# Gate and decay ranks as two accumulated products, an earlier key bonus, 64-column key-value products and another order of the levels

**Profiler page.** The page is one execution under the profiler, slowest core; times in us unless marked ns, Lnnn a source line. Parts: engine busy times, 40 slices in busy tenths (PEclk is TensorE's granted clock), DMA queues, the critical chain, the costliest instruction groups (busy, mean ns, idle before and its releaser), DMA issues. The chain is left out here.

```text
span 295.3 us, 5470 instructions; the slowest of 8 cores (276.5 to 295.3 us)
## 1 busy us (share of the span) xinstructions
PE 260.1 (88%) x2155; PEld 196.4 (67%) x2155; DVE 183.2 (62%) x311; ACT 125.3 (42%) x280; POOL 84.3 (29%) x94
## 2 busy tenths in 40 slices
PE   6898898799999889986897999969999998879486
PEld 2343485689989889955322687857977984735263
DVE  0497468349579767601359858996633264679992
ACT  2463262133624144320744996305653606634241
POOL 3000001748668765330002598200201100000400
PEclk9999958599999979999999799975555899999879
DMA  7999306211111111014000000000000000000001
GB/s 153 321 320 311 96 1 144 53 27 47 36 48 39 44 36 38 28 49 121 1 0 0 0 2 2 2 2 2 2 2 0 2 3 2 1 0 2 0 24 47
DMA packets 8905, 14.84 MB, mean 50 GB/s; under 512 B 1456, under 2 KB 6544, under 8 KB 8880
## 3 DMA queue, kind: packets, MB, share of 16 engines
q1 hardware_dynamic: 6352, 10.95, 12.7%
q0 software_dynamic: 1472, 3.02, 3.4%
q10 hardware_dynamic: 1056, 0.52, 0.6%
HBM read 11.93 MB, written 2.56 MB: 49 GB/s over the span
## 5 line engine op out<-in xcount | busy, mean ns | idle before, releaser
L612 POOL DMA_INDIRECT moe_picked<-moe_rows_dram,moe_token x23 | 25.5, 1109 | 53.5 <-DVE moe_token L702 47.5
L1196 PEld LDWEIGHTS l1a_quad<-l1a_q_pair,l1a_k_pair 128*64 128x64 f32 x768 | 32.7, 182 | 10.6 <-issue 10.6
L1196 PE MATMUL l1a_quad<-l1a_q_pair,l1a_k_pair 128*64 128x32 f32 (+1 forms) x768 | 33.9, 259 | 3.1 <-DVE l1a_k_pair L1569 2.5
L626 POOL DMA_INDIRECT moe_back_dram<-moe_y_rows,moe_dest x23 | 26.8, 1166 | 20.4 <-ACT moe_y_rows L886 16.6
L743 DVE TENSOR_TENSOR moe_h<-moe_b,moe_silu 128x512 f32<-128x512 f32 x23 | 15.7, 683 | 23.9 <-ACT moe_silu L880 8.6
L804 PE MATMUL moe_b<-moe_picked_t,moe_staged 128*128 128x128 f32 x184 | 27.2, 292 | 2.3 <-issue 2.3
L804 PEld LDWEIGHTS moe_b<-moe_picked_t,moe_staged 128*128 128x128 f32 x184 | 24.8, 207 | 3.0 <-issue 2.8
L812 PE MATMUL moe_b<-moe_picked_t,moe_staged 128*128 128x128 f32 x184 | 26.0, 288 | 0.0
L822 PE MATMUL moe_y<-moe_staged_down,moe_h 128*128 128x128 f32 x184 | 24.4, 276 | 0.4 <-issue 0.4
L812 PEld LDWEIGHTS moe_b<-moe_picked_t,moe_staged 128*128 128x128 f32 x184 | 24.1, 204 | 0.0
L822 PEld LDWEIGHTS moe_y<-moe_staged_down,moe_h 128*128 128x128 f32 x184 | 22.5, 193 | 0.6 <-issue 0.6
(11 more groups left out here) (280 smaller groups left out, 512.7 us busy)
## 6 DMA issues: line engine op xcount, KB each, us to landing
moe_weights<-in_moe_weights SPq DMA_DIRECT2D x8, 768.0 KB, 13.6
l_wide<-in_l_wide SPq DMA_DIRECT2D x1, 856.5 KB, 18.5
x<-in_x SPq DMA_DIRECT2D x2, 256.0 KB, 3.9
moe_rows_dram<-moe_rows SPq DMA_DIRECT2D x2, 256.0 KB, 2.5
moe_back<-moe_back_dram SPq DMA_DIRECT2D x2, 256.0 KB, 4.6
moe_back<-moe_back_dram ACTq DMA_DIRECT2D x2, 256.0 KB, 6.5
out_x<-x SPq DMA_DIRECT2D x4, 128.0 KB, 1.7
moe_picked<-moe_rows_dram,moe_token POOLq DMA_INDIRECT x23
```

The source lines that it names most:

```text
L612: pool.indirect_dma_start(out=picked[:, b, :], out_offset=None, in_=rows_dram, in_offset=bass.IndirectOffsetOnAxis(ap=token[:, b:b + 1], a ...
L626: pool.indirect_dma_start(out=back_dram, out_offset=bass.IndirectOffsetOnAxis(ap=dest[:, b:b + 1], axis=0), in_=y_rows[:, b, :], in_offset ...
L1196: last = mm(out[own_square, g, :], keys[:, u, g // H, g % H, own_square], queries(g // H, g % H, n), start=True, stop=True)
```

**Old kernel.**

| | before |
|---|---|
| time, median of 3 executions | 297.39 us (296.5 to 299.06) |
| the profiled execution, its own time | 297.15 us |
| its span, slowest core (core 1) | 295.3 us |
| spans of cores 0 to 7 | 280.0, 295.3, 290.6, 280.0, 292.7, 285.6, 276.5, 288.9 us |
| mean granted TensorE clock, cores 0 to 7 | 0.951, 0.890, 0.918, 0.951, 0.889, 0.910, 0.957, 0.905 |
| busy on core 1 | PE 260.1, DVE 183.2, ACT 125.3, POOL 84.3 us |
| core 1, the 48 q and k products (line 1101) | 168.08 to 179.35 us, 11.27 us |
| core 1, levels 3 to 5 (line 1196) | 196.83 to 228.28 us, 31.5 us |
| core 6, levels 3 to 5 (line 1196) | 187.22 to 209.18 us, 22.0 us |

**Computes.**

```python
def _L1_attn_ref(hidden_states, ...):
    x = hidden_states
    shifted = jnp.pad(x, ((0, 0), (1, 0), (0, 0)))[:, :-1]
    delta = shifted - x
    xl = jnp.tanh((x + delta * xp_mu) @ xp_W1.T)
    ...
    mur, muw, muk, muv, mug = (x5[:, :, i] for i in range(5))
    r = (x + delta * mur) @ r_W.T
    w = jnp.tanh((x + delta * muw) @ w_A.T) @ w_B.T + w_b
    k = (x + delta * muk) @ k_W.T
    v = (x + delta * muv) @ v_W.T
    g = jnp.tanh((x + delta * mug) @ g_A.T) @ g_B.T + g_b
    ...
    w = -jnp.exp(w)
    # scan over t:  o_t = q_t (h + u * k_t v_t);  h = h * exp(w_t) + k_t v_t
    o = rwkv6_scan(r, k, v, w, bonus)
    ...
    o = (o - mu) * jax.lax.rsqrt(var + EPS) * gn_w + gn_b
    o = o * (g * jax.nn.sigmoid(g))
    return o @ o_W.T
```

**Modification.** The decay's and the gate's mixes are dropped; each rank is now two accumulated products, one on the normed `x` and one on `z`. The order of the DVE work around them changes, the gate's rank moves behind level 2 and into bank 1, the key bonus comes ahead of the gate's tanh on ACT, and near products come after level 1 of both sequences. The gate, value and share products come behind a level's products instead of ahead of them, and the share of sequence 1 goes to the end, between the two state products. Each key-value product is split into two with 64 weight columns. One of the two warming products between the decay's steps goes.

```diff
         MIXES, LOWRANK_BANK, HEAD_BANK = [1, 0, 2, 3, 4], [1, 0, 2, 3], [2, 3, 1, 0]
+        MIXED = [0, 2, 3]
         LATE_BANK = {3: 1, 4: 0}
...
             def high(j):
                 for u in range(U):
-                    pool.wait_ge(mix_ready[u], MIXES.index(2 * j) + 1)
+                    pool.wait_ge(mix_ready[u], MIXED.index(2 * j) + 1)
                     nc.gpsimd.tensor_copy(z_parts(u, j, l1_weights.HIGH), z(u, 2 * j)).then_inc(z_high[u], 1)
             def first_totals(u):
...
                 xs = x[:, u * N:(u + 1) * N]
-                pool.wait_ge(q_scaled[u], NL - 1)
+                pool.wait_ge(q_scaled[U - 1], NL - 1)
                 pool.wait_ge(v_and_share_ready[u], NSQ + 1)
...
             def decay_rank(u):
-                pe.wait_ge(mix_ready[u], MIXES.index(1) + 1)
-                mm(bank[u][3][0:LR, :], wA, z(u, 1), start=True, stop=True).then_inc(wA_mm[u], 1)
+                pe.wait_ge(low_ready[u], 2)
+                mm(bank[u][3][0:LR, :], wA, xn[:, u, :], start=True, stop=False)
+                pe.wait_ge(x5_taken[u], MIXES.index(1) + 1)
+                mm(bank[u][3][0:LR, :], wA, z(u, 1), start=False, stop=True).then_inc(wA_mm[u], 1)
             def decay_products(u):
...
             def gate_rank(u):
-                pe.wait_ge(k_first[u], 1)
-                pe.wait_ge(mix_ready[u], 4)
-                mm(bank[u][2][0:LR, :], gA, z(u, 4), start=True, stop=True).then_inc(gA_mm[u], 1)
+                pe.wait_ge(merged[u], 1)
+                mm(bank[u][1][0:LR, :], gA, xn[:, u, :], start=True, stop=False)
+                mm(bank[u][1][0:LR, :], gA, z(u, 4), start=False, stop=True).then_inc(gA_mm[u], 1)
             def gate_product(u):
-                pe.wait_ge(merged[u], 1)
-                mm(bank[u][1], gB, lowrank[:, u, :], start=True, stop=True).then_inc(gB_mm[u], 1)
+                pe.wait_ge(gA_ready[u], 1)
+                mm(bank[u][2], gB, lowrank[:, u, :], start=True, stop=True).then_inc(gB_mm[u], 1)
             def v_products(u):
-                pe.wait_ge(merged[u], 1)
-                pe.wait_ge(mix_ready[u], 5)
+                pe.wait_ge(g_ready[u], 1)
+                pe.wait_ge(mix_ready[u], MIXED.index(3) + 1)
                 for t in range(T):
...
             def near_products(u):
-                pe.wait_ge(gA_ready[u], 1)
                 pe.wait_ge(uq_ready[u], H)
...
                 elif l == 3:
-                    gate_product(u)
                     pe.wait_ge(merged[u], 2)
                 elif l == 4:
-                    v_products(u)
-                    pe.wait_ge(g_ready[u], 1)
+                    pe.wait_ge(gA_ready[u], 1)
                 elif l == 5:
-                    gate_share(u)
                     pe.wait_ge(v_and_share_ready[u], NSQ)
...
                 pe.wait_ge(merged[u], MASKED)
-                pe.wait_ge(v_and_share_ready[u], NSQ + 1)
+                if u == 0:
+                    pe.wait_ge(v_and_share_ready[u], NSQ + 1)
                 for t in range(T):
...
                     for j in range(H):
-                        last = mm(outer_of(u, t, j), kT[:, u, t, j, :], v[:, u, t, j, :].rearrange("p (n v) -> p n v", n=NSQ),
-                                  start=True, stop=True)
+                        for half in range(2):
+                            features = slice(half * DK // 2, (half + 1) * DK // 2)
+                            last = mm(outer_of(u, t, j)[features], kT[:, u, t, j, features],
+                                      v[:, u, t, j, :].rearrange("p (n v) -> p n v", n=NSQ), start=True, stop=True)
                 last.then_inc(kv_mm[u], 1)
             def score_products(u):
...
                 mm(bank[u][3], mean, square[:, u, :], start=True, stop=True).then_inc(var_ready[u], 1)
-            def gate_share(u):
+            def gate_share(u, to):
                 pe.wait_ge(silu_ready[u], 2)
                 pe.wait_ge(merged[u], 3)
-                mm(bank[u][3], oW, g[:, u, :], start=True, stop=True).then_inc(out_mm[u], 1)
+                mm(to, oW, g[:, u, :], start=True, stop=True).then_inc(out_mm[u], 1)
             def output_product(u):
...
                 pe.wait_ge(low_ready[u], 2)
-                for m in MIXES[:3]:
+                x5_product(u, MIXES[0])
+            for u in range(U):
+                for m in MIXES[1:3]:
                     x5_product(u, m)
-            keep_warm(nc, bank[1][3], x[:, 0:N], 1)
             for u in range(U):
...
                 level_products(u, 1)
+            for u in range(U):
+                near_products(u)
+            for u in range(U):
+                level_products(u, 2)
+            for u in range(U):
                 gate_rank(u)
             for u in range(U):
-                near_products(u)
-            for l in range(2, NL):
-                for u in range(U):
-                    level_products(u, l)
+                level_products(u, 3)
+                gate_product(u)
+            for u in range(U):
+                level_products(u, 4)
+                v_products(u)
+            level_products(0, 5)
+            gate_share(0, bank[0][3])
+            level_products(1, 5)
             for u in range(U):
...
             score_products(1)
-            for u in range(U):
-                state_products(u)
+            state_products(0)
+            gate_share(1, bank[0][0])
+            state_products(1)
             for step in (centre_output, output_variance, output_product):
...
             def gate_rank(u):
                 act.wait_ge(gA_mm[u], 1)
-                A(lowrank[:, u, :], bank[u][2][0:LR, :], ACT.Tanh).then_inc(gA_ready[u], 1)
+                A(lowrank[:, u, :], bank[u][1][0:LR, :], ACT.Tanh).then_inc(gA_ready[u], 1)
             def copy_v(u):
...
             def copy_gate(u):
                 act.wait_ge(gB_mm[u], 1)
-                A(g[:, u, :], bank[u][1], ACT.Identity, bias=g_b).then_inc(g_ready[u], 1)
+                A(g[:, u, :], bank[u][2], ACT.Identity, bias=g_b).then_inc(g_ready[u], 1)
             def gate_silu(u):
...
                 A(silu_g[:, u, :], silu_g[:, u, :], ACT.Copy, scale=gn_w).then_inc(silu_ready[u], 1)
-            def copy_share(u):
+            def copy_share(u, of):
                 act.wait_ge(out_mm[u], 1)
-                A(share[:, u, :], bank[u][3], ACT.Copy).then_inc(v_and_share_ready[u], 1)
+                A(share[:, u, :], of, ACT.Copy).then_inc(v_and_share_ready[u], 1)
             def level_copies(u, l):
...
                 last.then_inc(copied[u], 1)
+            def copy_output(u):
+                B = bank[u]
+                act.wait_ge(o_mm[u], 1)
+                A(o[:, u, :].rearrange("p (t n c) -> p n t c", t=T, n=NSQ),
+                  quad[u][:, O_BANK:O_BANK + NSQ, 0:T * SQ].rearrange("p n (t c) -> p n t c", t=T), ACT.Copy).then_inc(o_ready[u], 1)
             def last_functions(u, s):
...
                         A(kT[:, u, t, :, :].rearrange("p h c -> p (h c)"), B[TURN_BANK[t]], ACT.Copy).then_inc(kT_ready[u], 1)
-                elif s == NL + 4:
-                    act.wait_ge(o_mm[u], 1)
-                    A(o[:, u, :].rearrange("p (t n c) -> p n t c", t=T, n=NSQ),
-                      quad[u][:, O_BANK:O_BANK + NSQ, 0:T * SQ].rearrange("p n (t c) -> p n t c", t=T), ACT.Copy).then_inc(o_ready[u], 1)
                 elif s == NL + 5:
...
             for u in range(U):
+                k_bonus(u)
+            for u in range(U):
                 gate_rank(u)
-                k_bonus(u)
             for u in range(U):
...
                 gate_silu(u)
+                copy_v(u)
             nc.scalar.preload_act_table_set(LN_EXP)
             for u in range(U):
-                copy_v(u)
-            for u in range(U):
                 level_copies(u, MASKED)
-            for u in range(U):
-                copy_share(u)
-                level_copies(u, MASKED + 1)
-            in_order(last_functions, LAST_STEPS)
+            level_copies(0, MASKED + 1)
+            copy_share(0, bank[0][3])
+            level_copies(1, MASKED + 1)
+            in_order(last_functions, LAST_STEPS[:1])
+            for u in range(U):
+                copy_output(u)
+                if u == 0:
+                    copy_share(1, bank[0][0])
+            in_order(last_functions, LAST_STEPS[1:])
         @block.vector
         def _(dve):
...
                     STT(z(u, m), x5_bank(u, m), x_bias[:, m:m + 1], delta[:, u, :], ALU.add, ALU.mult).then_inc(x5_taken[u], 1)
-            def mix_of(i, u):
-                m = MIXES[i]
-                dve.wait_ge(x5_taken[u], i + 1)
+            def mix_of(m, u):
+                dve.wait_ge(x5_taken[u], MIXES.index(m) + 1)
                 TT(z(u, m), z(u, m), xn[:, u, :], ALU.add).then_inc(mix_ready[u], 1)
-            def mix(i):
+            def mix(m):
                 for u in range(U):
-                    mix_of(i, u)
+                    mix_of(m, u)
             def low_rank_parts(u):
...
```

(39 more changed lines are left out.)

**Forecast.** The slowest core was taken as bound by a chain hopping between DVE, ACT and PE. Savings of 1.3 + 3 + 1 + 2.9 = 8.2 us, less handovers, gave -7.5 us: 290 us, range 282 to 295.

**Effect.** Faster: a run takes 4.9% less time than it did.

The changed kernel takes 282.12 us (median of 4 executions, 281.34 to 284.79) against 297.08 us (4 executions) before: a ratio of 0.951, 95% interval 0.944 to 0.958. The gain is 15 us, where 7.5 were forecast. The profiled execution took 284.79 us; its slowest core, core 2, has a span of 283.0 us.

A forecast was written before the change was run, and what follows sets the result against it.

The forecast's parts named there:

- a clock that stays up: Levels 3 to 5: denser PE work might keep slow cores at clock 1.0; some 8 us more, 282 us; no chance given.
- the rank would "partly" fill the gap: Ahead of level 3: the gate's rank partly fills the PE gap of 2.46 us; no saving of its own given.
- The front saves 1.3 us: Ahead of the decay rank: two DVE mixes go, added products run mostly before the scaled term is there; about -1.3 us.
- Level 3 starts some 3 us sooner: Middle: DVE mixes go or move and the key bonus ends earlier; third level's products start near 194, not 196.83 us.
- One gate share less in the levels, 1 us: Levels: one gate share leaves the stage, where PE is busy throughout at granted clock 0.50; about -1 us.
- Key-value products in halves, 2.9 us: End: 64-column weights in alternating halves save 1.5 us in each of two batches ahead of the second state scan; -2.9 us.
- Handovers lose some 0.7 us: Between engines: some of the summed 8.2 us is lost to handovers, leaving -7.5 us.
- The other side, a clock that falls earlier, 301 us: Front or levels fall to half clock earlier, the 11.3 us of q and k products double: 301 us; slower given 0.05.

**Why the prediction was right about the direction and wrong about the size.**

**The main cause of the 15 us is TensorE's clock in levels 3 to 5.** In the kernel before, PE stood idle for 2.46 us ahead of level 3, waiting for DVE's scaling of the keys, and all 8 cores fell to half clock (granted clock 0.5, 1.2 GHz) between 0.6 us ahead of level 3's start and 1.5 us behind it; five of them stayed there for 30.7 to 34.1 us, with PE busy all the time from level 3 on. A core that does so needs 49 to 52 us for the levels (from the first to the last level product), one that recovers after 3.4 us needs 38.5, and the slowest of eight cores is what counts. Only one execution has a trace, but in 14 others the slowest core had a mean clock of 0.89 to 0.91 too, where cores with spans of up to 280 us had 0.93 or more. With three warming products put into that gap and nothing else changed, the kernel of before took 284.33 us against 296.50, 12.2 of the 15 us; by the ratio to before, 0.951 for it and for the whole change alike, it is all of them. With the gap opened again in the changed kernel all 8 cores fell again, and it took 286.79 us against 282.12. The Trainium skill, TensorE: Matmul & The Clock Gate, section HAM oscillation, says that PE's idle waits let the clock gate close, and that a loop without them stays warm. The runs agree on the start of the fall: it came on all 8 cores at a gap of 2.46 us in the one kernel and of 3.0 to 3.5 us in the other, and on none with the gap filled. The waits in that section's example are longer than the 2.46 us that sufficed here.

The prediction kept the slow core's half clock in the levels as given and summed other savings to 7.5 us and 290 us; a clock that stays up it named beside the sum, with 8 us more and 282 us. **Leaving the clock out of the sum is the step that failed**: the runs put 12 to 15 us on it. The trace of the kernel before pointed there: the half-clock stretch began at the edge of the levels' one PE gap of over 2 us on all cores, and the prediction itself had the gate's rank move into it. The 8 us were too few as well. They compare levels 3 to 5 at 31.5 us with a core that took 22.0, but that core ran at half clock for 10.2 us itself; at full clock they take 17.3 to 17.6 us, 14 less than 31.5. So 282 us was met by luck in part: a clock worth more than 8 us, and other savings of far less than 7.5. The prediction said that the rank would "partly" fill the gap; four products of 0.87 us are 3.5 us, more than the gap, and PE's idle time there went to zero.

Step by step:

- *The front saves 1.3 us* (from the first x5 product to the first q product: two DVE mixes dropped, the added products mostly hidden): wrong in sign. On cores at full clock it became 0.9 us longer, 14.05 to 14.95 us, as each added 512-column product costs PE 0.87 us and isn't hidden. On the mean core it went from 14.25 to 15.53 us, as three cores fell to half clock there instead of one; over all traces such falls aren't clearly more frequent with the new rank (9 of 32 cores against 6). With the old decay rank, order and warming product put back, the changed kernel took 279.71 us, 2.4 less (1.9 by the ratios, whose intervals overlap).
- *Level 3 starts some 3 us sooner* (the two mixes, the earlier key bonus): the mechanism was right, and 3.1 us is what it is from the slowest core of before to that of after. But the term was read from one core whose q and k products ran late. On the other cores level 3 came 19.3 to 21.3 us after the first level product, and now comes after 14.5: 4.8 to 6.8 us sooner. At full clock the levels went from 37.3 us (before with the gap filled) to 32.0, where PE has no idle time in them on any core.
- *One gate share less in the levels, 1 us*: the stage loses 1.05 us by it at full clock, as PE's own work bounds the levels. Some 0.4 us come back between the state products, where it went: with key-value products of the same form the stage that ends there takes 12.44 us with the share in it and 12.03 without.
- *Key-value products in halves, 2.9 us*: right. The stage from the first of them to the last state product fell from 11.96 to 9.58 us, and with the old form alone put back it is 2.86 us longer. The kernel then took 283.55 us, 1.4 more, which the intervals don't tell from none. The Trainium skill, TensorEngine Tiling (Array Packing), section When to Use Tiling, has stationary operands of at most 64 columns as the case for two tiles side by side. The trace agrees as to the time: 64 products of 64 columns take 2.08 us, 32 of 128 take 3.68.
- *Handovers lose some 0.7 us*: far too small. PE now waits 3.88 us behind level 5, since ACT copies the share of sequence 0 only behind 4.3 us of level copies. In that wait every core falls to half clock for 6.8 us, and on the slowest core the key turns take 6.3 us instead of 4.1. From the last level product to the first key-value product it takes 9.96 us instead of 4.66. With the share's copy moved ahead it is 6.99, and 280.69 us in all. So the 5.3 us that the levels gained at full clock were given back behind them, 3 of them by ACT's order.
- *The other side, a clock that falls earlier, 301 us*: three cores did fall in the front, but for 3.4 us each, under 2 us of time.

At full clock the two kernels are nearly level: from the first x5 product to the last state product the mean core needs 79.7 us before with the gap filled, and 78.4 after (the stages named here and 11.4 us of q and k products). Their medians differ by 2.2 us and their ratios to before not at all, so the runs don't tell them apart.

What stays open is how long the half clock lasts. It held for up to 34.1 us where 64 level products took turns with one wide product or four of the value products; with four wide products in a row put behind level 3 of the kernel before it held 13.7 us at most, and where both sequences' level 3 products ran in a row at most 6.8. So the work on PE has a part in it. It doesn't decide alone: with the same program two cores of the kernel before were back after 3.4 us, one after 10.2 and five after 30.7 to 34.1.

**What to carry to other kernels.**

Where the slowest of several cores is the metric, compare the granted clock stage by stage on all cores before summing durations: a stretch at half clock that only some cores have, and that begins at one PE gap, can be worth more than the instructions saved around it (here 12 to 15 us, more than any other step of the change). Fill that gap with work that has to be done anyway, and check its length by the time that the filler takes from start to start. And an engine whose order decides a handover (ACT's level copies ahead of one 0.6 us copy) takes back what another engine has gained, so look at what waits last behind the stage that gets shorter.

**What the runs showed of the hardware.**

- A PE gap of 2.46 us went with a fall to half clock on 8 of 8 cores, and filled with products, with none. PE being busy for 16.00 of 16 us at half clock did not bring the full clock back: the stretch lasted 34.1 us on four cores.
- At half clock 64 level products of 32 columns take 3.63 us, at full clock 2.06; 64 products of 64 columns take 2.08 to 2.23 at full clock, hardly more than those of 32.
- A 512-column fp32 product is two instructions in the trace and takes 0.87 us on PE at full clock, start to start; its listed mean (605 ns for the old decay rank's) is of one instruction.
